# The first guess of the thresholds worked out on GpSimd, between the inverse roots and the turn of the first half

## What was changed

The moments' reduction stays on VectorE and signals `s_mom2`. The ten instructions behind it leave VectorE; GpSimd does the same sums in 13 instructions, each on 128x32 elements, after the inverse roots and ahead of the turn of the first half. `t0_next` and `step_next` have one buffer in place of two. ScalarE's square at g = 2 waits for `s_mom2` in place of `s_t0`, and VectorE waits for `s_t0` ahead of the next moments at g = 6. Unchanged lines and the removed ring index are cut.

```diff
-        t0_next = sb("t0_next", [P, 2, T, H])
-        step_next = sb("step_next", [P, 2, T, H])
+        t0_next = sb("t0_next", [P, T, H])
+        step_next = sb("step_next", [P, T, H])
...
+        s_mom2 = csig("s_mom2", lambda i: on("front", prev(i)))
...
-                        wait(act, s_t0, i, 2 * on("front", prev(i)))
+                        wait(act, s_mom2, i, on("front", prev(i)))
...
                     if (g, pos) == (6, 0):
                         wait_full(dve, i, 6, "x")
+                        wait(dve, s_t0, i, 2 * on("front", prev(i)))
...
                     if (g, pos) == (0, 1):
                         wait(dve, s_mom, i, 0)
-                        chain.add(dve.tensor_reduce(mom2[:, :, :], prod.rearrange("p t (d h) -> p t h d", d=DH), AX.X, ALU.add))
-                        chain.add(dve.tensor_tensor(mean2[:], mean[:], mean[:], ALU.mult))
-
-
-                    if (g, pos) == (0, 4):
-                        chain.wait()
-                        chain.add(dve.scalar_tensor_tensor(out=var[:], in0=mom2[:], scalar=Q_SCALE / S, in1=mean2[:], op0=ALU.mult,
-                                                           op1=ALU.subtract))
-                        chain.wait()
-                        chain.add(dve.tensor_scalar(var[:], var[:], 1e-12, None, ALU.max))
-                        chain.wait()
-                        chain.add(dve.tensor_scalar(dev[:].bitcast(I32), var[:].bitcast(I32), -0.5, ROOT_BITS, ALU.mult, ALU.add))
-                    if (g, pos) == (1, 1):
-                        chain.wait()
-                        chain.add(dve.tensor_tensor(mom2[:], dev[:], dev[:], ALU.mult))
-                        chain.wait()
-                        chain.add(dve.scalar_tensor_tensor(out=mom2[:], in0=mom2[:], scalar=-0.5, in1=var[:], op0=ALU.mult, op1=ALU.mult))
-                        chain.wait()
-                        chain.add(dve.scalar_tensor_tensor(out=devz[:], in0=mom2[:], scalar=1.5, in1=dev[:], op0=ALU.add, op1=ALU.mult))
-                    if (g, pos) == (1, 4):
-                        chain.wait()
-                        chain.add(dve.tensor_tensor(dev[:], devz[:], var[:], ALU.mult))
-
-                        wait(dve, s_thr, i, 0)
-                        chain.wait()
-                        dve.scalar_tensor_tensor(out=t0_next[:, bass.ds(r_t0, 1)].rearrange("p r t h -> p (r t) h"), in0=dev[:], scalar=Z0, in1=mean[:], op0=ALU.mult, op1=ALU.add).then_inc(s_t0.sem, 1)
-                        dve.tensor_scalar(step_next[:, bass.ds(r_t0, 1)].rearrange("p r t h -> p (r t) h"), dev[:], KAPPA, None, ALU.mult).then_inc(s_t0.sem, 1)
+                        dve.tensor_reduce(mom2[:, :, :], prod.rearrange("p t (d h) -> p t h d", d=DH), AX.X, ALU.add).then_inc(s_mom2.sem, 1)
...
-                    tt(step_r[f][:, 2], step_next[:, bass.ds(r, 1), :, hs].rearrange("p r t h -> p (r t) h"), ones_like([P, T, HH]), ALU.mult)
+                    tt(step_r[f][:, 2], step_next[:, :, hs], ones_like([P, T, HH]), ALU.mult)
...
-                    tt(thr[f][:, 4], t0_next[:, bass.ds(r, 1), :, hs].rearrange("p r t h -> p (r t) h"), ones_like([P, T, HH]), ALU.mult, but=1)
+                    tt(thr[f][:, 4], t0_next[:, :, hs], ones_like([P, T, HH]), ALU.mult, but=1)
...
+                if on("front", prev(i)):
+                    wait(pool, s_mom2, i, 1)
+                    tt(mean2[:], mean[:], mean[:], ALU.mult)
+                    ts(mom2[:], mom2[:], Q_SCALE / S, ALU.mult, but=1)
+                    tt(var[:], mom2[:], mean2[:], ALU.subtract)
+                    ts(var[:], var[:], 1e-12, ALU.max)
+                    ts(dev[:].bitcast(I32), var[:].bitcast(I32), -0.5, ALU.mult, ROOT_BITS, ALU.add)
+                    tt(mean2[:], dev[:], dev[:], ALU.mult)
+                    tt(mean2[:], mean2[:], var[:], ALU.mult)
+                    ts(mean2[:], mean2[:], -0.5, ALU.mult, 1.5, ALU.add)
+                    tt(devz[:], mean2[:], dev[:], ALU.mult)
+                    tt(dev[:], devz[:], var[:], ALU.mult)
+                    ts(devz[:], dev[:], Z0, ALU.mult)
+                    chain.wait()
+                    pool.tensor_tensor(t0_next[:], devz[:], mean[:], ALU.add).then_inc(s_t0.sem, 1)
+                    pool.tensor_scalar(step_next[:], dev[:], KAPPA, None, ALU.mult).then_inc(s_t0.sem, 1)
                 if sets_on(i, TURN[0]):
                     wait(pool, s_thrT, i, 1 if sets_on(i, TURN[1]) else 0)
                 turn(TURN[0])
```

More of the change, by code:

```diff
@@ L984, in body @@
                 r_next = ring(dve, i, 2, RING_V) if fr else None
-                r_t0 = ring(dve, i, 1, 2) if on("front", prev(i)) else None
                 r_back = ring(dve, i, -5, RING_V) if bk else None
@@ L1420, in settle @@
                     ii = i if f == 0 else prev(i)
-                    r = ring(pool, i, 1 if f == 0 else 0, 2)
                     if on("c3", ii):
```

## The computation

```python
def _evolved_attention(x, Wq, bq, Wk, bk, Wv, bv, Wo, bo, Wt, bt, Wg, bg):   # x 32x256x128, 16 heads of 8
    q, k, v = heads(x @ Wq + bq), heads(x @ Wk + bk), heads(x @ Wv + bv)
    qn, kn = q / norm(q), k / norm(k)
    scores = jnp.einsum('bhqd,bhkd->bhqk', qn, kn)
    temp = jax.nn.sigmoid(x.mean(axis=1) @ Wt + bt) + 0.5
    scores = scores / temp[:, None, None, :]
    vals, idx = jax.lax.top_k(scores, 64)          # 64 of 256 keys in every row
    w = jax.nn.softmax(vals, axis=-1)
    attn = zeros.at[rows, idx].set(w)
    out = attn @ v, then @ Wo + bo
    gate = jax.nn.sigmoid(x @ Wg + bg)
    return gate * out + (1.0 - gate) * x
xn = _layernorm(x)
return x + _evolved_attention(xn, ...) + xn @ sign(W_ffn).T
```

## The kernel as it stood

| what | before |
|---|---|
| median of 3 runs | 2118.09 us |
| profiled execution: its own time, and its span | 2114.05 us, 2111.8 us |
| busy: TensorE, VectorE, ScalarE, GpSimd | 76%, 79%, 72%, 72% of the span |
| window 1000 to 1061 us (61 us), busy: TensorE, VectorE, ScalarE, GpSimd | 55.30, 57.16, 53.98, 50.86 us |
| granted TensorE clock in that window | 0.97 |
| one pass of the body: the last part of the thresholds of the second half starts at 1054.39 us and next at 1107.90 us | 53.5 us |
| the ten small VectorE instructions on the first guess, mean times summed (mean2 0.185, var 0.521 and 0.415, dev 0.358, mom2 0.207 and 0.192, devz 0.213, dev 0.219, t0_next 0.200, step_next 0.304) | 2.8 us a pass |

### Profiler output for the unedited kernel

How to read it: one execution, slowest core, us unless ns; L and a number is a source line. 1 busy time by engine, 2 the same in 40 slices (tenths; PEclk the granted TensorE clock), 3 DMA queues, 4 the chain that set the end, 5 groups by cost and what they waited for, 6 DMA issues and landing times. The chain is left out here.

```text
span 2111.8 us, 70963 instructions
## 1 busy us (share of the span) xinstructions
PE 1595.6 (76%) x21931; PEld 1248.0 (59%) x21932; DVE 1678.8 (79%) x3821; ACT 1522.7 (72%) x2190; POOL 1520.0 (72%) x4121
## 2 busy tenths in 40 slices
PE   2367889988888998989999999999988877650111
PEld 1245677776666777767777777777677765530010
DVE  5313799999999999999999999999999988872333
ACT  2356788888888888888888888888888976450000
POOL 5565788888888888888888888888888878720000
PEclk9856999999999999999999999999999998655555
DMA  1211111111111111111111111111111000000000
GB/s 36 77 57 53 55 48 52 51 51 51 51 51 51 51 51 51 51 50 50 50 50 51 50 50 50 50 50 50 50 50 55 29 12 8 7 11 21 20 19 23
DMA packets 86571, 92.11 MB, mean 44 GB/s; under 512 B 7008, under 2 KB 81824, under 8 KB 81824
## 3 DMA queue, kind: packets, MB, share of 16 engines
q1 hardware_dynamic: 85344, 90.02, 12.3%
q10 hardware_dynamic: 1088, 0.52, 0.1%
HBM read 45.95 MB, written 40.63 MB: 41 GB/s over the span
## 5 line engine op out<-in xcount | busy, mean ns | idle before, releaser
L618 PE MATMUL slot<-q_stack,k_stack 128*128 (+1 forms) x5120 | 817.8, 291 | 192.5 <-DVE mask_d L1169 127.8
L833 ACT ACTIVATE mask_a<-slot 128x1024 bf16<-128x1024 f32 x768 | 763.4, 1024 | 111.3 <-PE slot L618 98.8
L618 PEld LDWEIGHTS slot<-q_stack,k_stack 128*128 (+1 forms) x5120 | 485.0, 100 | 419.9 <-issue 179.6
L1127 DVE MAX8 top<-p_sel 128x8 f32<-128x256 f32 x1024 | 387.1, 418 | 46.4 <-issue 42.3
L1169 DVE TENSOR_SCALAR mask_d<-slot 128x1024 bf16<-128x1024 f32 x256 | 310.8, 1214 | 62.5 <-PE slot L618 60.7
L649 PE MATMUL p_sel<-k_stack,q_stack 128*128 (+1 forms) x1024 | 267.6, 285 | 26.4 <-DVE top L1127 21.9
L652 PE MATMUL p_sel<-neg_ident,mask_d 128*128 128x128 bf16 x2048 | 269.2, 227 | 0.0
L629 PE MATMUL p_cnt<-half_bf,mask_a 128*128 128x1 bf16 x6144 | 232.3, 164 | 14.8 <-ACT mask_a L833 14.0
L629 PEld LDWEIGHTS p_cnt<-half_bf,mask_a 128*128 128x128 bf16 x6144 | 216.8, 97 | 27.3 <-ACT mask_a L833 15.7
L652 PEld LDWEIGHTS p_sel<-neg_ident,mask_d 128*128 128x128 bf16 x2048 | 207.0, 101 | 16.9
L669 PE MATMUL slot<-v_parts,p_hi 128*128 (+1 forms) x2048 | 159.3, 178 | 32.2 <-DVE p_lo L1186 16.9
(11 more groups left out here) (243 smaller groups left out, 3254.4 us busy)
## 6 DMA issues: line engine op xcount, KB each, us to landing
k_stack<-parts_scratch SPq DMA_DIRECT2D x32, 576.0 KB
q_stack<-parts_scratch SPq DMA_DIRECT2D x96, 192.0 KB
parts_scratch<-parts SPq DMA_DIRECT2D x64, 192.0 KB, 2.0
value_scratch<-v_parts SPq DMA_DIRECT2D x32, 200.0 KB, 2.2
q_stack<-thrT SPq DMA_DIRECT2D x320, 12.0 KB
x_in<-in_L_attn_x SPq DMA_DIRECT2D x32, 128.0 KB, 2.2
base_scratch<-base_r SPq DMA_DIRECT2D x32, 128.0 KB, 1.9
gate_scratch<-gate_r SPq DMA_DIRECT2D x32, 128.0 KB, 1.7
```

The lines of the kernel that those rows point to most:

```text
L618: mm = pe.matmul(slot[SLOT[st]][:, hh * 512 + kt * S:hh * 512 + (kt + 1) * S], operand(k_stack, st, h, kt * P, P), operand(q_stack, st, h, ...
L833: act.activation(mask_a[j][:, :, :, :].rearrange("p a t s -> p (a t s)"), slot[SLOT[C[j]]][:, :], ACT.Sign).then_inc(s_mask[j].sem, 1)
L1127: ins = dve.max(top8[gp // 4][:, qt, hp, :], p_sel[:, qt * S:(qt + 1) * S])
```

## Timing with the edit

The kernel now needs 2.2% more time.

The kernel takes 2164.26 us, the median of 4 runs (2163.82 to 2168.46), against 2117.1 us before: a ratio of 1.0222, 95% interval 1.0196 to 1.0247, so 47 us slower. The profiled execution's span is 2166.6 us.

What follows compares the result with a forecast made beforehand. GpSimd was to set the pass: 4.4 us added against 4.1 us idle, likeliest +0.2 us a pass, +6 us over some 30 passes, less 2 to 3 us at the ends: 2121 us, between 2098 and 2142 us.

Steps and rivals of the forecast that it cites:

- what would bound the kernel: Steady loop: GpSimd works about 53.8 us a pass without a pause and sets the pass; VectorE's gain becomes waiting.
- the first half's thresholds: Ready at 1079.9 us before; forecast about 4.4 us later, just about when TensorE wants them.
- the idle time to be filled: GpSimd's wait for ScalarE's copy of the values: 36.7 us in nine passes, 4.1 us a pass.
- the block: 13 chained 128x32 instructions put on GpSimd: 0.30 to 0.33 us apiece, 4.0 us a pass.
- dropped ring index: Ring index no longer needed after the change; gives back perhaps 0.3 us a pass.
- the slow instructions: About one GpSimd instruction in 17 takes some 0.9 us longer than its like, adding 0.7 us a pass.

## Looking back

### Why the prediction was wrong

- **The cause.** The change put 5.1 us a pass on GpSimd, 4.1 us of its own and 1.0 us of stalls under a VectorE instruction, and GpSimd had 3.1 us a pass to spare. GpSimd then works 54.9 us a pass and waits 0.3 us, and the pass went from 53.26 to 55.24 us; the kernel took 2164.26 us in place of 2117.1 us. Shown three ways: with 13 unused GpSimd instructions in the same place and nothing taken off VectorE the kernel took 2197.78 us; with the same 13 in the place where GpSimd used to wait, 2194.7 us; and four GpSimd instructions of the inverse roots left out moved the last thresholds of the loop from 1926.00 to 1888.48 us in the changed kernel, but from 1867.75 to 1867.96 us, next to nothing, in the old one.
- **Right: what would bound the kernel.** The prediction had GpSimd's order fill up, set the pass and turn VectorE's gain into waiting for thresholds. The traces show this. But it had the first half's thresholds come just when TensorE wants them, and they came later: TensorE waited for them in 21 of 23 passes, 36.7 us in all.
- **Wrong: the idle time to be filled.** The prediction took 4.1 us a pass of idle time from a stretch of nine passes, and 53.5 us for a pass. Over 24 passes GpSimd waits 3.1 us in a pass of 53.26 us, since a third of the passes had only 1.4 us of the wait. This is the largest miss, 1.0 us a pass: GpSimd's work before was 50.1 us a pass and not 49.4 us.
- **Undersized: the block.** The 13 instructions were put at 4.0 us and with their slow ones at 4.7 us, less 0.3 us for a dropped ring index, 4.4 us in all. They took 5.13 us, and the ring index gave back about 0.2 us; GpSimd's work grew by 4.8 us, a miss of 0.4 us. In the changed kernel with VectorE's subtraction `p_lo` made to read one tile in place of two, the 13 take 4.07 to 4.08 us in most passes. So their own lengths were right, and the stalls were the miss: 1.05 us, not 0.7 us.
- **Misread: the slow instructions.** "One in 17 takes 0.9 us longer" was read as a rate per GpSimd instruction. They come from VectorE's `p_lo`, a subtraction of two SBUF tiles, once in each of the 8 steps of a pass, and it holds up whatever GpSimd runs then. In most passes one of the eight fell into GpSimd's idle time and cost nothing; with the gap filled, all eight cost: some 7.5 us a pass in place of 6.5 us. So part of the idle time was never free: to fill it is to take on these stalls. With that subtraction turned into a one-input copy of nearly the same length, the changed kernel took 2087.4 us and the old one 2104.82 us. The Trainium skill, "SBUF — State Buffer", section "Who interferes with whom", states that a VectorE instruction with two SBUF inputs contends with a GpSimd instruction that reads SBUF. These two runs agree: with one input no GpSimd instruction over 0.7 us too long is left.
- **Not foreseen: waits that stay.** Work of 54.9 us still left 0.3 us a pass of waiting for the values' copy, in 10 of 23 passes. Ahead of each of these waits TensorE had waited 1.7 us or more for thresholds; that the one makes the other isn't shown, as other such passes had no wait.
- **The range.** The three misses lie on one side. The forecast change of a pass was 4.4 - 4.1 = +0.3 us, and it was 4.8 - 3.1 + 0.3 = +2.0 us. That is 1.7 us a pass too little, over some 30 passes about 50 us. In the profiled runs the last thresholds of the loop came 58 us later and the end 55 us later. The medians differ by 47 us, where +3 us was forecast, and the upper end of 2142 us was passed.

### What to carry to other kernels

Before work is moved to an engine, take its idle time from the whole steady stretch, not from a few passes, and ask what that idle time hides. Where GpSimd's instructions are now and then much longer than their like, look at what VectorE does at those moments. Here its subtraction of two SBUF tiles of 128x1024 was paid for by both engines (about 0.95 us a time on GpSimd, and 1259 and 1313 ns against 1198 and 1208 ns on VectorE), and instructions of the same size with a single input, or with one of two from PSUM, were not. When GpSimd has no slack, freeing VectorE is worth little; the same move is a loss of 47 us with the stalls and a gain of 17 us without them.

### What the runs showed of the hardware

- GpSimd instructions of 128x32 took about 0.25 us with two tiles, 0.29 us with a tile and one scalar and 0.22 us with a tile and two scalars, each with about 0.08 us to the next that depends on it: the one that does less arithmetic is the slower one.
- A stall lasted as long as what was left of VectorE's instruction: an instruction of 0.29 us that began 0.20 us into a `p_lo` of 1.21 us took 1.17 us. Between 300 and 1600 us, half of the 165 stalled instructions before ended within 0.15 us behind their `p_lo`, and none ended ahead of it; of the 189 after, half ended within 0.14 us. Under each scalar-tensor-tensor instruction of VectorE of the same size, but with one input in PSUM, 2.1 to 2.8 GpSimd instructions began and ended on average. Under `p_lo` none did.
- Rounding of the inverse roots changes the time by itself: one round less sent 6 heads in place of 4 to the exact pass behind the loop, which took 86 us more in the old kernel and 85 us more in the changed one.
